# Two layers on eight cores: state weights first, expert weights in two transfers, output weights cast in DRAM, four output tiles

**Profiler page.** How to read it: one execution, slowest core, us unless ns; L and a number is a source line. 1 busy time by engine, 2 the same in 40 slices (tenths; PEclk the granted TensorE clock), 3 DMA queues, 4 the chain that set the end, 5 groups by cost and what they waited for, 6 DMA issues and landing times.

```text
span 2079.8 us, 28420 instructions; the slowest of 8 cores (2062.1 to 2079.8 us)
## 1 busy us (share of the span) xinstructions
PE 1829.5 (88%) x9404; PEld 858.5 (41%) x9404; DVE 930.8 (45%) x1430; ACT 468.1 (23%) x737; POOL 332.4 (16%) x398
## 2 busy tenths in 40 slices
PE   2589789999999899999999979988988999895674
PEld 2334334444444444444444434444444445442232
DVE  2364345555542155555522585223222333232677
ACT  2622012222212122222111321222322333220000
POOL 0200001100000000010000112023223333223442
PEclk9799899999999999999999999999999999997888
DMA  7957666699964459999554795166576665749886
GB/s 194 179 97 172 142 152 128 109 129 132 132 133 117 130 89 131 134 131 129 82 147 117 128 115 171 76 223 240 167 252 218 214 221 164 257 121 268 270 279 230
DMA packets 93869, 339.07 MB, mean 163 GB/s; under 512 B 19424, under 2 KB 19680, under 8 KB 85024
## 3 DMA queue, kind: packets, MB, share of 16 engines
q0 software_dynamic: 51536, 230.07, 54.7%
q1 hardware_dynamic: 42192, 107.18, 14.7%
HBM read 573.22 MB, written 123.21 MB: 335 GB/s over the span
## 4 chain that ended last, share of the span: by engine, by line
PE 70%; DMA 17%; DVE 6%; issue 4%; ACT 2%; another core or an unknown queue 0%; DVEq 0%; POOL 0%; SPq 0%; ACTq 0%; POOLq 0%
PE PS L978 21%; PE PS L1054 10%; PE PS L1177 10%; DMA EW<-wcat,WIX 7%; PE PS L1212 5%; PE PS L1158 3%; PE PS L1152 3%; PE PS L994 3%; PE PS L980 3%; PE PS L870 2%; PE PS L987 2%; DVE XT L1677 2%; DMA x1p<-XS 2%; DMA out<-XT 2%; DMA XT<-x1d 2%
## 5 line engine op out<-in xcount | busy, mean ns | idle before, releaser
L978 PE MATMUL PS<-XNT,STR 128*128 128x512 bf16 x2048 | 487.6, 381 | 3.6 <-DVE XAALL L1365 2.6
L1177 PE MATMUL PS<-EW,XRT 128*128 128x512 bf16 x1264 | 309.9, 390 | 42.3 <-DMA EW<-wcat,WIX 41.0
L978 PEld LDWEIGHTS PS<-XNT,STR 128*128 128x128 bf16 x2048 | 197.6, 98 | 236.3 <-issue 14.8
L1414 DVE TENSOR_TENSOR AR<-PS,SR 128x512 bf16<-128x512 f32 x256 | 175.9, 687 | 247.3 <-ACT SR L797 234.0
L797 ACT ACTIVATE SR<-PS 128x512 bf16<-128x512 f32 x256 | 139.5, 595 | 510.2 <-PE PS L980 502.4
L1054 PE MATMUL PS<-WD,ACTT 128*128 128x512 bf16 x1024 | 227.9, 381 | 0.2 <-issue 0.2
L1518 DVE TENSOR_TENSOR EA<-PS,ES 128x512 bf16<-128x512 f32 x79 | 54.6, 691 | 325.0 <-PE PS L1177 325.0
L1177 PEld LDWEIGHTS PS<-EW,XRT 128*128 128x128 bf16 x1264 | 121.6, 100 | 182.1 <-issue 60.0
L1212 PE MATMUL PS<-EW,EAT 128*128 128x512 bf16 x632 | 149.3, 379 | 1.0 <-ACT EAT L784 1.0
L1054 PEld LDWEIGHTS PS<-WD,ACTT 128*128 128x128 bf16 x1024 | 99.6, 98 | 119.3 <-issue 3.0
L509 POOL DMA_INDIRECT EW<-wcat,WIX x79 | 79.2, 1002 | 407.7 <-PE PS L1212 325.7
(11 more groups left out here) (209 smaller groups left out, 1902.8 us busy)
## 6 DMA issues: line engine op xcount, KB each, us to landing
wcat<-w POOLq DMA_DIRECT2D x48, 1024.0 KB, 15.5
ysd<-YB SPq DMA_DIRECT2D x158, 256.0 KB
STR<-st POOLq DMA_DIRECT2D x64, 608.0 KB, 8.8
XS<-x SPq DMA_DIRECT2D x32, 512.0 KB, 9.6
WD<-wd POOLq DMA_DIRECT2D x16, 512.0 KB, 10.2
x1p<-XS SPq DMA_DIRECT2D x16, 512.0 KB, 6.2
XST<-x1p SPq DMA_DIRECT2D x16, 512.0 KB, 3.5
x1d<-XST SPq DMA_DIRECT2D x16, 512.0 KB, 4.1
```

The source lines that it names most:

```text
L978: pe.matmul(bank[:, :], lhsT=w[:, k * 1024 + dc * 128:k * 1024 + (dc + 1) * 128], rhs=XNT[:, dc, tok], start=dc == 0, stop=False)
L1177: m = pe.matmul(PS[bank][:, :], lhsT=XRT[p % 2][:, dc, :], rhs=w[:, lo + dc * 512:lo + (dc + 1) * 512], start=dc == 0, stop=dc == 7)
L1414: vec.tensor_tensor(AR[n % 4][:, :], PS[2 + i % 2][:, :], SR[n % 3][:, :], OP.mult).then_inc(*a_ready.inc(n))
```

**Timings so far.**

- median of 3 runs: 2104.43 us (2089.95 to 2250.34)
- profiled execution, its own time: 2081.36 us
- its span (slowest core): 2079.8 us (cores 2062.1 to 2079.8)
- busy PE / DVE / ACT / POOL: 1829.5 / 930.8 / 468.1 / 332.4 us
- chain that ended last: PE 70%, DMA 17%, DVE 6%, issue 4%, ACT 2%
- moved by DMA: 339.07 MB, mean 163 GB/s
- 60 to 120 us: PE busy 38.22, DMA share 1.02, 183 GB/s
- 1950 to 2080 us: PE busy 81.03, DVE busy 91.83, DMA share 0.75, 252 GB/s

**Reference program.**

```python
# layer 0: state-space branch and a mixture of 8 low-rank experts, both on the normalized x
xn = layernorm(x)
u, gate = split(xn @ W_in.T)
b_t, dt_t = u @ W_state.T, min(softplus(u @ W_dt.T + b_dt), 10)
h = scan(decay * h + (1 - decay) * b_t)          # 128 states
z = (h @ W_C.T) * silu(gate) + xn * D
x = x + z @ W_out.T + expert_ffn(xn)             # 4096 hidden, 2 of 8 low-rank experts
# layer 1: linear recurrence and 16 routed experts (4 per token) with a shared one
xn = layernorm(x)
attn = scan(lam * h + (1 - lam) * (xn @ b_w.T + b_b)) @ c_w.T + c_b
y = sum_k c_k * (silu(xn @ w1[e_k]) * (xn @ w3[e_k])) @ w2[e_k]   # 512 hidden
z = silu(xn @ ws1) * (xn @ ws3) @ ws2
x = x + attn + y + z
```

**Modification.** At the start GpSimd asks for the state weights WSD and WUN at once, and x tiles 4 to 15 wait until WUN is in. The copies of transposed tiles go from ScalarE to VectorE, and the order of both, and of TensorE, is rearranged around them. The DRAM copy of the expert weights is split into w13c and w2c, each with its own indirect transfer and semaphore; w1/w3 of block p+4 wait for the h3 product of block p, w2 of block p+3 for the output of block p-1. CW and WS2 are cast to BF16 in DRAM during layer 0, and SyncE loads these copies. Two of the early casts of expert weights are moved ahead of the store of the masks. The output stage has four XT buffers where it had two. The routing one-hots read F16 operands.

```diff
-    wcat = nc.dram_tensor("wcat", [E1 * 128, 12288], BF16, kind="Internal").ap()
+    w13c = nc.dram_tensor("w13c", [E1 * 128, 8192], BF16, kind="Internal").ap()
+    w2c = nc.dram_tensor("w2c", [E1 * 128, 4096], BF16, kind="Internal").ap()
+    cwb = nc.dram_tensor("cwb", [128, 8192], BF16, kind="Internal").ap()
+    ws2b = nc.dram_tensor("ws2b", [128, 8192], BF16, kind="Internal").ap()
...
-        XT = [at(f"XT{i}", OB + 4 * KB * i, [128, D], F32) for i in range(2)]
-        CB = at("CB", OB + 8 * KB, [128, D], F32)
+        NXT = 4
+        XT = [at(f"XT{i}", OB + 4 * KB * i, [128, D], F32) for i in range(NXT)]
+        CB = at("CB", OB + 26 * KB, [128, D], F32)
...
+                if i == 4:
+                    sync.wait_ge(*w_in["wun"].val(0))
...
+                if p == NP - 4:
+                    sync.wait_ge(*outw_cast.val(0))
+                    sync.wait_ge(*ey_full.val(2 * p + 1))
+                    sync.dma_start(out=CW[:, :, :].rearrange("p a b -> p (a b)"), in_=cwb
+                                   ).then_inc(*w_in["outw"].inc(0, 16))
+                if p == NP - 3:
+                    sync.wait_ge(*ey_full.val(2 * p + 1))
+                    sync.dma_start(out=WS2[:, :, :].rearrange("p a b -> p (a b)"), in_=ws2b
+                                   ).then_inc(*w_in["outw"].inc(0, 16))
             sync.wait_ge(*rt_full.val(NP - 1))
-            for i in range(2):
+            sync.wait_ge(*e3_full.val(NP - 1))
+            for i in range(NXT):
                 sync.dma_start(out=XT[i][:, :], in_=x1d[i * 128:(i + 1) * 128, :]
                                ).then_inc(*xt_in[i].inc(i, 16))
+            sync.wait_ge(*ea_ready.val(NP - 1))
+            sync.wait_ge(*at_full.val(NP - 1))
             sync.dma_start(out=CB[:, :], in_=W["cb"].broadcast_to([128, D])).then_inc(*cb_in.inc(0, 16))
             for i in range(NT):
                 sync.wait_ge(*p_v.val((i, "y3")))
-                sync.dma_start(out=out[i * 128:(i + 1) * 128, :], in_=XT[i % 2][:, :]
-                               ).then_inc(*p_out[i % 2].inc(i, 16))
-                sync.wait_ge(*p_out[i % 2].val(i))
-                if i + 2 < NT:
-                    sync.dma_start(out=XT[i % 2][:, :], in_=x1d[(i + 2) * 128:(i + 3) * 128, :]
-                                   ).then_inc(*xt_in[i % 2].inc(i + 2, 16))
+                sync.dma_start(out=out[i * 128:(i + 1) * 128, :], in_=XT[i % NXT][:, :]
+                               ).then_inc(*p_out[i % NXT].inc(i, 16))
+
+                if i >= 1:
+                    sync.wait_ge(*p_out[(i - 1) % NXT].val(i - 1))
+                    if i - 1 + NXT < NT:
+                        j = i - 1 + NXT
+                        sync.dma_start(out=XT[j % NXT][:, :], in_=x1d[j * 128:(j + 1) * 128, :]
+                                       ).then_inc(*xt_in[j % NXT].inc(j, 16))
+            sync.wait_ge(*p_out[(NT - 1) % NXT].val(NT - 1))
...
         def cast_expert(pool, n):
-            e, (nm, off) = n // 3, (("w1", 0), ("w3", 4096), ("w2", 8192))[n % 3]
-            pool.dma_start(out=wcat[e * 128:(e + 1) * 128, off:off + 4096], in_=W[nm][e]
+            e, (nm, dst, off) = n // 3, (("w1", w13c, 0), ("w3", w13c, 4096), ("w2", w2c, 0))[n % 3]
+            pool.dma_start(out=dst[e * 128:(e + 1) * 128, off:off + 4096], in_=W[nm][e]
                            ).then_inc(*wcat_out.inc(0, 16))
 
-        def load_expert(pool, s, j):
-            b = s * SL + j
-            pool.indirect_dma_start(out=EW[s][:, :], out_offset=None, in_=wcat,
+        def load_w13(pool, p):
+            s, b = p % NS, (p % NS) * SL + p // NS
+            pool.indirect_dma_start(out=EW[s][:, 0:8192], out_offset=None, in_=w13c,
                                     in_offset=bass.IndirectOffsetOnAxis(ap=WIX[:, b:b + 1], axis=0),
                                     bounds_check=last_row[0], oob_is_err=False
-                                    ).then_inc(*ew_in[s].inc(j, 16))
+                                    ).then_inc(*ew13_in[s].inc(p, 16))
+
+        def load_w2(pool, p):
+            s, b = p % NS, (p % NS) * SL + p // NS
+            pool.indirect_dma_start(out=EW[s][:, 8192:12288], out_offset=None, in_=w2c,
+                                    in_offset=bass.IndirectOffsetOnAxis(ap=WIX[:, b:b + 1], axis=0),
+                                    bounds_check=last_row[0], oob_is_err=False
+                                    ).then_inc(*ew2_in[s].inc(p, 16))
+
+        def cast_out(pool, nm, dst, lo):
+            pool.dma_start(out=dst[:, lo:lo + 4096], in_=W[nm][:, lo:lo + 4096]
+                           ).then_inc(*outw_cast.inc(0, 16))
...
-            pool.wait_ge(*xs_in[3].val(3))
             load_w(pool, "wsd", WSD, 2048, 2048)
             load_w(pool, "wun", WUN, 8192, 2048)
-            for i in range(8, NT):
+            for i in range(8, 12):
                 pool.wait_ge(*xs_in[i % 8].val(i))
             load_w(pool, "wga", WGA, 8192, 2048)
-            pool.dma_start(out=WC[:, :], in_=W["wc"]).then_inc(*w_in["wc"].inc(0, 16))
+            pool.dma_start(out=WC[:, :], in_=W["wc"]).then_inc(*w_in["wga"].inc(0, 16))
             load_w(pool, "gw0", GW0, 64, 64)
+            for i in range(12, NT):
+                pool.wait_ge(*xs_in[i % 8].val(i))
             load_w(pool, "wot", WOT, 8192, 2048)
...
-            for n in (4,):
+            for n in (0, 3, 6):
                 pool.wait_ge(*o_full.val(n))
                 cast_expert(pool, next(parts))
...
-            for n in (12, 16):
+            for n in (9, 12):
                 pool.wait_ge(*o_full.val(n))
                 cast_expert(pool, next(parts))
             pool.wait_ge(*xa_v.val((1, 1, 1, 2)))
             pool.dma_start(out=xa_sp, in_=XAALL[:, :]).then_inc(*spill.inc(("xa",), 16))
-            for n in (20, 24):
-                pool.wait_ge(*o_full.val(n))
-                cast_expert(pool, next(parts))
...
                             for t in (0, 2, 4, 6):
                                 pool.wait_ge(*dn_full.val(2 * t + 1))
                                 cast_expert(pool, next(parts))
+                                if t in (2, 6):
+                                    cast_out(pool, "cw", cwb, 1024 * (t - 2))
             pool.wait_ge(*zz_full.val((U(1, NFC - 1, 1), 1)))
             load_w(pool, "bw", BW, 8192, 2048)
             for t in (1, 3, 5, 7):
                 pool.wait_ge(*dn_full.val(16 + 2 * t + 1))
                 cast_expert(pool, next(parts))
+                if t in (1, 5):
+                    cast_out(pool, "ws2", ws2b, 1024 * (t - 1))
...
+            pool.dma_start(out=IOT[:, :], in_=W["gcon"][:, 64:192]).then_inc(*w_in["routing"].inc(0, 16))
...
-            load_expert(pool, 0, 0)
-            load_expert(pool, 1, 0)
+            load_w13(pool, 0)
+            load_w2(pool, 0)
+            load_w13(pool, 1)
+            load_w2(pool, 1)
             pool.wait_ge(*h_ready.val(7))
-            load_expert(pool, 3, 0)
+            load_w13(pool, 3)
+            load_w2(pool, 3)
             pool.wait_ge(*s3_full.val((3, 7)))
-            load_expert(pool, 2, 0)
+            load_w13(pool, 2)
+            load_w2(pool, 2)
             for p in range(NP):
                 if p + NXR < NP:
                     pool.wait_ge(*rt_full.val(p))
                     load_rows(p + NXR)
-                if 1 <= p and p + 3 < NP:
+
+                if p + NS < NP:
+                    pool.wait_ge(*e3_full.val(p))
+                    load_w13(pool, p + NS)
+                if p >= 1 and p - 1 + NS < NP:
                     pool.wait_ge(*ey_full.val(2 * (p - 1) + 1))
-                    load_expert(pool, (p + 3) % NS, (p + 3) // NS)
-
-            pool.wait_ge(*ey_full.val(2 * (NP - 4) + 1))
-            load_w(pool, "cw", CW, 8192, 2048)
-            pool.wait_ge(*ey_full.val(2 * (NP - 3) + 1))
-            load_w(pool, "ws2", WS2, 8192, 2048)
+                    load_w2(pool, p - 1 + NS)
...
-                for j in range(5):
-                    i = 4 * tb + j
-                    if j < 4:
-                        if i >= 2:
-                            act.wait_ge(*xt_full.val(i - 2))
-                        act.activation(XNB0[i % 2][:, :], XS[i % 8][:, :], AF.Identity,
-                                       bias=NM0[:, i:i + 1], scale=RS0[:, i:i + 1]
-                                       ).then_inc(*xn_ready.inc(i))
-                    if j > 0:
-                        act.wait_ge(*xt_full.val(i - 1))
-                        act.copy(XNT[:, :, (i - 1) * 128:i * 128],
-                                 pb(6 + (i - 1) % 2).rearrange("p (c t) -> p c t", c=8, t=128)
-                                 ).then_inc(*xnt_ready.inc(i - 1))
+                for i in range(4 * tb, 4 * tb + 4):
+                    if i >= 2:
+                        act.wait_ge(*xt_full.val(i - 2))
+                    act.activation(XNB0[i % 2][:, :], XS[i % 8][:, :], AF.Identity,
```

(112 more changed lines are left out.)

**Estimate beforehand.** TensorE was taken to hold the chain for 70% of the span, but not to set the tail's pace. Terms of -35, -15, -28 and -18 us summed to -96 of 2104; the forecast was 2003 us, range 1965 to 2040.

**After the run.** The edit saved 5.1% of the run time.

The changed kernel takes 0.9491 of the time of the kernel before, 95% interval [0.9449, 0.9532]. The forecast was 2003 us with a range of 1965 to 2040. In three of its six executions one die (four of the eight cores) ran at a lower clock, so that their median of 2043.95 us says little and the ratio leaves them out; the other three took 1984.99, 1991.62 and 1998.61 us. The profiled execution took 1991.62 us, where that of the kernel before took 2081.36 us.

The account below looks back on a forecast made before the run.

Parts of the forecast that it names:

- Expert blocks: Expert matmul stage: requesting w1 and w3 a block earlier removes nearly all 41.0 us of TensorE's weight waits, -35 us.
- Output weights: Before the output stage: BF16 copies on another queue are there when the last block ends, gathers no longer behind them, -28 us.
- the last cast transfer of WS2 holds the chain for 28.6 us: End of expert blocks: loading WS2 with a cast takes 28.6 us of the chain, the basis for -28 us.
- Tail: Output tiles: four XT buffers take store and load trips off the chain, leaving VectorE or DMA, -18 us over 16 tiles.
- 9.4 to 11.3 forecast: Output tiles: us per tile left after the change, from 3.15 MB at 252 GB/s and share 0.75, against 11.8 before.
- Start: Kernel start: state weights requested at once and ScalarE freed of 16 transposed-tile copies, against TensorE's waits, -15 us.
- VectorE gains what ScalarE loses: Kernel start: the 16 transposed-tile copies of 1.0 us each move to VectorE, a reason for taking only -15 us.
- The way to a slower end: Start and end: earlier casts and more transfers stretch the start, output weights and gathers collide, about 2120 us; no separate chance.

**Why the prediction was right, and where two of its terms were not.**

The main cause of the gain is the expert weights. The blocks took 520.0 us before and take 467.5 us now, 52.5 of the 96.4 us in the profiled spans. With this part alone put back (one transfer of 3 MB, requested after the output of the block four earlier) the blocks took 522.4 us and the ratio to the kernel before rose from 0.9491 to 0.9732.

The forecast of 2003 us held: 1985.0 to 1998.6 us were measured, and its sum of -96 us is that of the stages, -96.4. (By that sum it should have said 2008 us from 2104; for the 5 us more it gives no reason.) The mechanisms were right at all places but the start, where they were mixed, but that the sum came out so closely is luck: the gain of the expert blocks was put 17.5 us too low and that of the output weights 18.6 us too high.

- Expert blocks, forecast -35 us, measured -52.5. The mechanism was right: TensorE's waits for weights went from 41.0 us to 0.2 in the mean of the cores. The step that failed is the size: it took 35 of the 41 us of waits and put the clock at nothing. Behind 8 of the 14 waits of the slowest core TensorE ran at its lower clock level for a time, so that eight matmuls took up to 3.57 us instead of 1.89. With the change the granted clock of the stage was 0.99 to 1.00 where it had been 0.96 to 0.98, and TensorE was busy in it for 462.2 us where it had been 476.4 (mean of the cores). The block of 5.8 us that the forecast counted with ("458 us over 79 blocks") is one without a wait, 5.85 us on the timeline; the stage itself lasted 520.0 us, 6.6 a block. It was also right to name both the split of the transfer and the earlier request: with two transfers, both requested at the old moment, the blocks took 487.8 us, so that of the 54.9 us that one transfer costs (522.4 against 467.5) the split is worth 34.6 and the earlier request 20.3.
- Output weights, forecast -28 us, measured -9.4 from the last expert matmul to the first bias addition (32.4 to 23.0), and 10.9 when this part alone was put back. The step that failed is "the last cast transfer of WS2 holds the chain for 28.6 us", read as 28.6 us that would vanish. The transfer began 6.4 us before TensorE ran out of expert matmuls, and TensorE waited only 22.7 us for it (20.1 in the mean of the cores). The 9.5 us that were to pass "before VectorE's first tile" lie within that tile, between its first two additions, and the trace does not name what was waited for. The weights do leave the chain, and TensorE's first output matmul comes 6.5 us after the last expert one instead of 20.5. But VectorE's first tile also needs the bias tile and the gathers, and these wait for the last stores of expert rows: in the changed kernel one such store stands on the chain with 8.37 us and the bias tile, issued behind the four XT loads and with row gathers beside it, with 17.54. With the bias tile loaded three blocks before the end the first addition came only 4.1 us sooner, because TensorE, which waited for the second output weight, was next.
- Tail, forecast -18 us, measured -21.5. Four buffers took the store and load trips off the chain: with two of them put back the output tiles took 176.3 us instead of 147.7. What would be left was named as VectorE or the DMAs, and both are seen. The distance between tiles is now about 9.5 us ((147.7 - 5.8) / 15, with 5.8 us from a tile's bias addition to the start of its last one). VectorE's own instructions, one after the other, make 8.7 us of it, and the rest is its waits for gathered rows, 13.0 us in all, while the DMAs run at a share of 0.99 and 323 GB/s in the first half of the tail where they ran at 0.82 and 269 GB/s. The 9.5 us lie near the lower end of the 9.4 to 11.3 forecast; before it was 10.9, where the forecast took 11.8. For the 11.3 it shows no working.
- Start, forecast -15 us, measured -14.5. The number was hit by mixed reasons: TensorE's wait of 18.3 us for the state weights WUN went, but x tiles now come later and the longest wait for a normalized tile grew from 16.9 to 31.4 us; both kinds of wait together went from 58.6 to 44.5 us in the mean of the cores. A wait for the routing masks also fell from 9.9 to 1.9 us, and new waits for VectorE took up about as much. With the old order of loads and the rest of the change left in, the feed-forward started at 269.8 us, against 266.7 with the change and 281.2 before. So about 3 us (2.4 to 6.7, by the spread of this stage from run to run) come from the state weights first and about 11 from what else was changed there, VectorE's copies and the new order around them among it. The step that failed is that the forecast counted these as about even ("VectorE gains what ScalarE loses").
- The way to a slower end, that more transfers in flight stretch the DMA-bound start and collide at the end, did not happen on the whole. A trace of it may be there: in the changed kernel TensorE waits for VectorE's copies of expert rows, whose buffers wait for their stores (11.3 us on the slowest core, 3.3 us in the mean), where before it did not.

What stays open: the casts of expert weights moved ahead of the store of the masks, the F16 routing operands and, within the start, VectorE's copies were not tried alone. In the output projection the wait for x tiles is 2.5 to 26.4 us from core to core after the change and 11.9 to 13.4 before, with means of 13.7 and 12.7; the earlier casts may be behind that spread, which is argued and not shown.

**What to carry to other kernels.**

Price a wait of TensorE at more than its length where the granted clock dips beside it: here 41.0 us of waits were worth 52.5, though only 8 of 14 waits were followed by slow matmuls. Look at the matmuls right behind each wait. Where a buffer's parts have different first and last readers, give each part its own transfer and semaphore: the part needed first waits for fewer bytes, and it can be asked for as soon as its own last reader is done; here these two were worth 34.6 and 20.3 us. A long transfer on the chain is worth at most the wait that it causes (here 22.7 us of 28.6), and of that only the distance to the next thing its consumer needs (10.9): list all of a stage's inputs with their landing times before taking the whole piece as gain.

**What the runs showed of the hardware.**

The clock was the surprise. In the expert stage of the kernel before, a wait of 3.00 us was followed by eight matmuls at the lower level just as one of 4.93 us was (3.57 us for eight), and the two windows of 10 us that hold them had a granted clock of 0.83 and 0.66. A wait of 2.75 us was followed by eight matmuls in 1.89 us at one place and in 2.82 us at another. With the waits gone, all eight cores kept a granted clock of 0.99 to 1.00 through this stage of 467.5 us. The load of the bias tile (0.5 MB) took 17.5 us to land when issued after the last block, behind four loads of x1 tiles and with row gathers beside it, and 7.5 us when issued three blocks earlier; which of the neighbours slowed it is not shown.
